# A fused Mamba and mixture-of-experts kernel: lead products three to a block, earlier folds, a last fold in two parts, and a different form of the bias products and of the spreads

**Profile.** One profiled execution on the slowest core, in us unless ns is written; L12 is line 12 of the kernel. 1 busy time (PEld: TensorE's weight loads), 2 busy tenths in 40 slices (PEclk: granted clock), 3 DMA queues, 4 the chain that ended last, 5 costly groups with the idle time before them and its releaser, 6 DMA issues.

```text
span 131.4 us, 2230 instructions; the slowest of 8 cores (130.8 to 131.4 us)
## 1 busy us (share of the span) xinstructions
PE 116.4 (89%) x732; PEld 64.8 (49%) x732; DVE 108.7 (83%) x185; ACT 82.5 (63%) x176; POOL 103.7 (79%) x77
## 2 busy tenths in 40 slices
PE   6779998899989899985599956999999999999990
PEld 6434854434454235422155324599698787434430
DVE  5119987799869999999999999998892289999942
ACT  3138484998865988999684694869991145450000
POOL 5899999989999999999999999999992026650000
PEclk9999999999999999999999999999999999999999
DMA  3999810568888663989731796000000000000004
GB/s 115 193 251 284 341 65 10 160 109 211 276 232 212 228 102 65 267 219 324 207 49 36 195 319 210 2 0 0 5 0 0 0 2 5 0 0 0 0 4 155
DMA packets 5775, 15.94 MB, mean 121 GB/s; under 512 B 586, under 2 KB 1514, under 8 KB 5124
## 3 DMA queue, kind: packets, MB, share of 16 engines
q1 hardware_dynamic: 5764, 15.80, 43.2%
HBM read 11.05 MB, written 0.56 MB: 88 GB/s over the span
## 4 chain that ended last, share of the span: by engine, by line
PE 57%; DVE 21%; issue 8%; ACT 7%; DMA 4%; SPq 1%; DVEq 1%; ACTq 0%
PE ps L1353 12%; PE ps L1303 11%; PE ps L1191 8%; DVE lead L945 7%; PE ps L1134 5%; PE ps L1249 4%; DMA home<-in_ctxT 4%; DVE home L965 4%; DVE ps L965 4%; PE ps L1209 3%; PE ps L1154 3%; ACT ps L780 3%; ACT ps L795 2%; DVE home L971 2%; PE ps L1220 2%
## 5 line engine op out<-in xcount | busy, mean ns | idle before, releaser
L1191 PE MATMUL ps<-diag_a,suffix 128*128 128x512 f32 x64 | 33.6, 626 | 2.7 <-DVE lead L945 1.9
L795 ACT ACTIVATE ps<-dd_own,home 128x255 f32<-128x255 f32 x64 | 27.9, 468 | 3.8 <-DVE home L965 2.1
L669 POOL TENSOR_TENSOR home<-dd_own,b_own 128x1024 f32<-128x1024 f32 x12 | 28.0, 2371 | 0.6 <-DMA dd_own<-dd 0.6
L965 DVE TENSOR_TENSOR_SCAN home<-ps,home 128x512 f32<-128x512 f32 x20 | 24.1, 1214 | 0.0
L677 POOL TENSOR_TENSOR home<-home,c_own 128x1024 f32<-128x1024 f32 x10 | 23.5, 2362 | 0.0
L780 ACT ACTIVATE ps<-ps 128x512 f32<-128x512 f32 x32 | 18.3, 574 | 8.2 <-PE ps L1191 8.2
L945 DVE TENSOR_TENSOR lead<-ps,du_t 128x512 f32<-128x512 f32 x32 | 21.4, 678 | 0.8 <-ACT ps L780 0.6
L1303 PE MATMUL ps<-x,w_down 128*128 128x256 f32 x72 | 17.8, 387 | 0.9 <-DVE lead L945 0.7
L1191 PEld LDWEIGHTS ps<-diag_a,suffix 128*128 128x128 f32 x64 | 10.1, 189 | 13.1 <-issue 12.4
L1353 PE MATMUL ps<-w_up,diag_a 128*128 128x512 f32 x36 | 16.0, 594 | 0.0
L1303 PEld LDWEIGHTS ps<-x,w_down 128*128 128x128 f32 x72 | 13.0, 190 | 3.6 <-issue 2.2
(11 more groups left out here) (139 smaller groups left out, 173.7 us busy)
## 6 DMA issues: line engine op xcount, KB each, us to landing
dd_own<-dd SPq DMA_DIRECT2D x16, 256.0 KB, 5.2
w_down<-in_down_w SPq DMA_DIRECT2D x2, 1152.0 KB, 10.7
home<-in_down_rows SPq DMA_DIRECT2D x1, 2048.0 KB, 8.7
w_up<-in_up_w SPq DMA_DIRECT2D x1, 1280.0 KB
z<-in_xz SPq DMA_DIRECT2D x1, 1024.0 KB, 11.1
w_up<-in_up_w SPq DMA_DIRECT2D x1, 1024.0 KB
home<-in_ctxT SPq DMA_DIRECT2D x2, 256.0 KB, 4.2
x<-in_xT SPq DMA_DIRECT2D x1, 512.0 KB, 8.0
```

The costliest lines, as they stand in the source:

```text
L669: nc.gpsimd.tensor_tensor(block_states(j).rearrange("p (s l) -> p s l", l=HALF), dd_own[:, j % DD_RING, 1, None, :].broadcast_to([P, OWN, ...
L795: nc.scalar.activation(decay_bank(h)[:, k * HALF + 1:(k + 1) * HALF], dd_own[:, j % DD_RING, 0, 1:HALF], ACT.Exp, scale=a_own[:, j, s:s + ...
L965: nc.vector.tensor_tensor_scan(to, decay_bank(h), half_states(h), 0.0, ALU.mult, ALU.add).then_inc(scanned, 1)
L1191: nc.tensor.matmul(ps[:, bank, :], suffix[:, c, t * P:(t + 1) * P], diag_a[:, c, g * GROUP:(g + 1) * GROUP, :].rearrange("p n e -> p (n e) ...
```

**Starting point.**

| | before |
|---|---|
| time, median of 3 runs | 133.16 us (132.93 to 133.16) |
| the profiled execution: time / span | 133.15 us / 131.4 us |
| spans of the 8 cores | 130.8 to 131.4 us |
| granted TensorE clock | 0.998 to 1.000 |
| PE busy | 116.4 us, 89% |
| DVE busy | 108.7 us, 83% |
| POOL busy | 103.7 us, 79% |
| ACT busy | 82.5 us, 63% |
| chain that ended last | PE 57%, DVE 21%, issue 8%, ACT 7% |

**Reference program.**

```python
def step(state, xs):
    d_t, B_t, C_t, u_t = xs
    dA = jnp.exp(d_t[..., None] * A)
    state = state * dA + (d_t * u_t)[..., None] * B_t[:, None, :]
    return (state, jnp.einsum('ben,bn->be', state, C_t))
...
y = y + D[None, :, None] * u
y = y * jax.nn.silu(z)
...
probs = softmax(x @ gate_w.T)
rw, sel = jax.lax.top_k(probs, 2)
combine = zeros.at[arange(T)[:, None], sel].add(rw / rw.sum(-1))
down = einsum('td,ebd->teb', x, wd) + bd[None]
h = gelu(down) * combine[:, :, None]
expert_out = einsum('teb,edb->td', h, wu) + combine @ bu
shared = gelu(x @ ws_d.T + bs_d) @ ws_u.T + bs_u
out = expert_out + shared
...
x = x + tanh(g_xattn[0]) * ssm(ctx_1024, layernorm(x), ...)
x = x + tanh(g_ffn[0]) * ffn(layernorm(x), ...)
```

**Patch.** Lead units: nine before block 0, as before, and then three in each block, so that they are used up in block 7 (before: in block 10). The picks that start chunks 1 and 2, the gates of chunks 0 to 2 and their folds stand at earlier places of the order; gates at halves 12, 18 and 27 instead of 18, 23 and 29. Block 11 is weighed on VectorE too, and GpSimd's order of outers and weighs is another. The pick of chunk 0 is in two parts, and chunk 3's pick goes to another bank. On TensorE the fold of the last chunk is in two parts: states 0 and 1, which the first half of each block holds, and then states 2 and 3; what stands ahead of it and behind it in the order is regrouped. The spreads no longer multiply ones by a diagonal tile that VectorE makes; they take the token column, broadcast, as weights against the identity, in two products. The table of combination weights is laid out so that the transposed columns of token tile 0 stand in rows 0 to 8 and those of tile 1 in rows 32 to 40; both tiles' bias products run on these row groups before the last two up products, which add to them. The transpose of the table stands at up product 11 instead of 16. ScalarE's second residual tile comes after the copy of the reciprocal deviation.

```diff
 W_HALF = WIDE // HALVES
 N_HALVES = N_BLOCKS * HALVES
-WEIGHED_ON_DVE = (5, 8, 15)
+WEIGHED_ON_DVE = (5, 8, 11, 15)
 FIRST_UNITS = 9
-AHEAD = 11
-CATCH_UP = 3
+UNITS_PER_BLOCK = 3
 START_LATE = (2,)
-GATE_AT = {18: 0, 23: 1, 29: 2}
-AFTER_GATE_ON_ACT = {0: ("scan", 22), 1: ("scan", 27), 2: ("scan", 30)}
+GATE_AT = {12: 0, 18: 1, 27: 2}
+AFTER_GATE_ON_ACT = {0: ("scan", 17), 1: ("scan", 21), 2: ("scan", 29)}
 EXPS_AHEAD, DECAYS_AHEAD = 3, 3
 DECAYS_FROM = 3
-Z_AFTER_HALF = {5: "exp_z", 8: "log_z", 10: "sigmoid_z"}
+Z_AFTER_HALF = {3: "exp_z", 5: "log_z", 7: "sigmoid_z"}
 FOLD_FIRST_AT = 13
 DU_ON_PE = {2: 3}
 DU_ON_ACT = {2: 4, 3: 7}
 KEEP_ON_ACT = {0: 1, 4: 2}
 KEEP_LAST_AFTER_SUMS = 6
 SUMS_AT = {0: 6}
-DOWN_BEFORE_FOLD = 5
+PICK_AT = {9: 1, 14: 2}
 DOWN_BEFORE_STATES = 6
-SHARED_LATE = 2
 ROWS_FROM = 22
 FIRST_STEPS = (
     ("delta", 0), ("suffix", 0), ("mean", 0), ("du", 0), ("keep", 0),
...
 def units_until(j):
-    if j == 0:
-        return FIRST_UNITS
-    return min(len(LEADS), AHEAD + 2 * j - max(0, CATCH_UP - j))
+    return min(len(LEADS), FIRST_UNITS + UNITS_PER_BLOCK * j)
...
-        yield from (("multiply", i) for i in range(first, middle))
         if j == 0:
             yield "start", 0
             yield "clear", 2
+        yield from (("multiply", i) for i in range(first, middle))
         if HALVES * j in GATE_AT:
             yield "gate", GATE_AT[HALVES * j]
         if j % BLOCKS == BLOCKS - 1 and j + 1 < N_BLOCKS and j // BLOCKS not in START_LATE:
...
     yield from weighs(0, 2)
     yield from outers(8, 9)
-    yield from weighs(2, 3)
+    yield from weighs(2, 4)
+    yield "gate", 0
     yield from outers(9, 10)
-    yield from weighs(3, 4)
+    yield from weighs(4, 5)
     yield from outers(10, 12)
-    yield from weighs(4, 6)
-    yield "gate", 0
-    yield from outers(12, 13)
-    yield from weighs(6, 7)
-    yield from outers(13, 14)
-    yield from weighs(7, 8)
+    yield from weighs(6, 8)
+    yield from outers(12, 14)
+    yield from weighs(9, 10)
     yield from outers(14, 16)
-    yield from weighs(8, 16)
+    yield from weighs(10, 16)
...
         if m == DU_ON_PE[2]:
             yield "du", 2
-        if (m - 2) % per_chunk == per_chunk - 1 and m > per_chunk + 1:
-            yield "pick", (m - 2) // per_chunk
+        if m in PICK_AT:
+            yield "pick", PICK_AT[m]
         if m == per_chunk:
             yield "sum", m - 1
             yield "du", 3
+            yield "pick_first", 0
+        yield "arg", 2 * m + 1
+        if m == per_chunk:
             yield "pick", 0
-        yield "arg", 2 * m + 1
-        if m != per_chunk:
+        else:
             yield "sum", m - 1
         if m == FOLD_FIRST_AT:
             yield "skip", 0
             yield "fold", 0
-    yield from (("down", (e, 0)) for e in (4, 5, 0, 1))
+    yield from (("down", (e, 0)) for e in (4, 5))
     yield "sum", pairs - 1
+    yield from (("down", (e, 0)) for e in range(4))
     yield "skip", 1
     yield "fold", 1
+    yield from (("down", (e, 0)) for e in (6, 7))
     yield "pick", NW - 1
-    yield from (("down", (e, 0)) for e in (2, 3))
-    yield from (("down", (e, 0)) for e in (6, 7))
-    yield "down", (NX, 0)
-    yield "tokens", 0
-    yield "squares", 0
-    yield from (("down", (e, 1)) for e in range(0, DOWN_BEFORE_FOLD))
-    yield "down", (NX, 1)
+    yield from (("down", (e, 1)) for e in range(0, 8))
+    for c in range(2):
+        yield "down", (NX, c)
+        yield "tokens", c
+        yield "squares", c
     yield "skip", 2
     yield "fold", 2
-    yield from (("down", (e, 1)) for e in range(DOWN_BEFORE_FOLD, 8))
-    yield "tokens", 1
-    yield "squares", 1
-    yield "skip", NW - 1
     yield from (("down", (e, 2)) for e in range(0, DOWN_BEFORE_STATES))
-    yield from (("down", (NX, c)) for c in range(2, SHARED_LATE))
+    yield "down", (NX, 2)
     yield "tokens", 2
     yield "squares", 2
-    yield "fold", NW - 1
-    yield "turn", 0
-    yield "turn", 1
-    yield "turn", 2
-    yield from (("down", (NX, c)) for c in range(SHARED_LATE, NW))
-    yield "tokens", 3
-    yield from (("down", (e, 2)) for e in range(DOWN_BEFORE_STATES, 6))
-    yield "squares", 3
-    yield from (("down", (e, 2)) for e in range(6, 8))
-    yield from (("down", (e, 3)) for e in range(0, 1))
+    yield "skip", NW - 1
+    yield "fold_first", NW - 1
+    yield "fold_last", NW - 1
+    yield from (("turn", c) for c in range(NW - 1))
+    yield "tokens", NW - 1
+    yield "down", (NX, NW - 1)
+    yield "squares", NW - 1
+    yield "turn", NW - 1
     yield "spread", 0
-    yield "turn", 3
-    yield from (("down", (e, 3)) for e in range(1, 3))
+    yield from (("down", (e, 2)) for e in range(DOWN_BEFORE_STATES, 8))
+    yield from (("down", (e, 3)) for e in range(0, 2))
     yield "spread", 1
-    yield from (("down", (e, 3)) for e in range(3, 8))
+    yield from (("down", (e, 3)) for e in range(2, 8))
...
 Y_BANK = 4
-PICK_BANKS = (0, 4, 4, 0)
+PICK_BANKS = (0, 4, 4, 4)
 STAT_BANK, MEAN_BANK = 6, 7
 DOWN_BANKS = (5, 5, 6, 6, 7, 7, 0, 0, 3)
...
 UPS = [(e, t) for e in range(NE) for t in range(TT)]
+COMB_TURNED_AT = 11
 WARM_BANK = 4
...
         share = sb("share", [P, 5, TT, 1])
-        comb = sb("comb", [P, TT, P])
+        comb = sb("comb", [P, TT * (P + BLOCK)])
...
             sp.dma_start(z[:], xz.rearrange("(c p) d -> p c d", p=P)).then_inc(z_loaded, DMA)
-            sp.dma_start(b_up[0:NE, :], up_b).then_inc(up_loaded, DMA)
+            for t in range(TT):
+                sp.dma_start(b_up[t * BLOCK:t * BLOCK + NE, :], up_b).then_inc(up_loaded, DMA)
...
                 act.wait_ge(lead_summed, GROUPS * (c + 1))
                 if c >= 2:
-                    act.wait_ge(picked, c - 1)
+                    act.wait_ge(picked, c)
                 nc.scalar.activation(lead_sum[:, c % 2].rearrange("p (e g) -> p e g", g=GROUPS),
                                      ps[:, LEAD_SUM_BANK, :].rearrange("p (g e) -> p e g", g=GROUPS),
...
             act.wait_ge(norm_spread, 1)
             nc.scalar.activation(shift[:], ps[:, SPREAD_BANK, 0:HALF], ACT.Copy).then_inc(shift_ready, 1)
             keep_residual(0)
-            keep_residual(1)
             act.wait_ge(norm_spread, 2)
             nc.scalar.activation(rstd[:], ps[:, SPREAD_BANK, HALF:2 * HALF], ACT.Copy).then_inc(rstd_ready, 1)
+            keep_residual(1)
             def gelu(e):
...
             def start_states(c, first, last):
-                dve.wait_ge(picked, c + 1)
+                dve.wait_ge(picked, 1 if (c, last) == (0, 1) else c + 2)
                 dve.wait_ge(outer_ready, BLOCKS * c + last)
                 at_start = first_of_states(c)[:, first:last]
                 picks = ps[:, PICK_BANKS[c], HALF:HALF + NS].rearrange("p (j s) -> p j s", s=OWN)
...
             assert norms[0] == NORM_VAR
-            norm(nc.vector.tensor_tensor(diag_t[:, 0], ident[:, None, :].broadcast_to([P, TT, P]), mean_t.broadcast_to([P, TT, P]), ALU.mult))
-            assert norms[0] == NORM_MEAN
             find_best(0, logits)
             first_of_best(0, best)
-            dve.wait_ge(rstd_raised, 1)
-            norm(nc.vector.tensor_tensor(diag_t[:, 1], ident[:, None, :].broadcast_to([P, TT, P]), rstd_t.broadcast_to([P, TT, P]), ALU.mult))
-            assert norms[0] == NORM_STEPS
             settle()
             step(nc.vector.scalar_tensor_tensor(left[:], best[:], -3e38, logits, ALU.mult, ALU.add))
             settle()
             find_best(2, left[:])
             step(nc.vector.tensor_tensor(share[:, 4], found[:, 2], found[:, 0], ALU.subtract))
             settle()
...
                 last.then_inc(lead_summed, 1)
-            def pick_states(c):
+            def pick_states(c, first, last):
                 pe.wait_ge(lead_sum_ready, c + 1)
+                if (c, first) == (0, 1):
+                    pe.wait_ge(h0_ready, 1)
                 if c >= 1:
                     pe.wait_ge(h0_ready, started(c - 1))
-                for r in range(BLOCKS):
+                if c >= 2:
+                    pe.wait_ge(x2_ready, c - 1)
+                for r in range(first, last):
                     last = nc.tensor.matmul(ps[:, PICK_BANKS[c], HALF + r * OWN:HALF + (r + 1) * OWN],
                                             lead_sum[:, c % 2, r * P:(r + 1) * P], pick[:], start=True, stop=True)
                 last.then_inc(picked, 1)
...
                     pe.wait_ge(diag_d_ready, 1)
-                pe.wait_ge(h0_ready, started(NW - 2))
+                pe.wait_ge(h0_ready, started(min(c + 1, NW - 1)))
                 nc.tensor.matmul(ps[:, Y_BANK, 0:HALF], diag_d[:, c, :], u[:, c, HALF:L], start=True, stop=False)
-            def sum_blocks(c):
-
-                last = BLOCKS * (c + 1)
-                if halves_weighed(HALVES * last) > 0:
-                    pe.wait_ge(weighed_dve, halves_weighed(HALVES * last))
-                pe.wait_ge(weighed_pool, weighed_until(last, False))
```

(72 more changed lines are left out.)

**Estimate beforehand.** The prediction took TensorE to carry the chain unbroken from the last lead sum to the end, its last fold waiting for the last weigh. Terms: 0.65 + 0.6 + 0.86 - 0.4 = 1.7 us gained, so 131.5 us; range 130.2 to 133.0.

**Effect.** The kernel now needs 9.8% more time.

The changed kernel takes 146.18 us (145.97 to 146.39) where the kernel before takes 133.16: slower, ratio 1.098, 95% interval [1.095, 1.100]. The forecast was 131.5. In some executions, of whatever kernel, the cores of one die show a lower clock than the others and the time is some per cent longer; the ratios here leave such executions out.

A forecast was written before the change was run, and what follows sets the result against it.

The forecast's parts named there:

- VectorE ends at about 101.9 us, its new waits being 1.2 us: Scan: block 11's two weighs add 2 x 0.69 us, denser lead units 1.2 of waits; fold ends near 103.0, 0.4 lost.
- TensorE's backlog of down products is what delays the last fold: Last fold: begins at 100.64 us, needs 1.93; backlog forward and half folded early leave about 0.95 behind the last weigh.
- 0.65 us gained from the last fold to the token sums: Behind the last fold: with down products out of the way, the token sums' copy starts 2.0 us later, not 2.66.
- 0.6 more from there to the first add: Token sums' copy to first up-product add: 9.6 us, nearly all VectorE steps, gets 0.6 shorter without two diagonal products.
- The two bias products side by side save 0.86 us: End of the up products: bias products of 0.86 and 0.87 us run together on separate rows and banks, 0.86 gained.
- The strongest way to the other side: Scan and end: three units a block overload engines, VectorE 3 to 4 us later, bias products serial: 134.0 us; slower 0.11.

The follow-up runs named there:

- the tail of the change alone: Kernel before with only the split last fold, TensorE's order behind it, new spreads, bias products and table transpose; 133.24 us, ratio 1.000.
- the late wait alone filled: Changed kernel plus six zero products before the shared expert's down product of chunk 0; 142.47 and 142.76 us, in two other executions 147.84 and 150.47.

**Why the prediction was wrong.**

The changed kernel took 146.18 us, the kernel before 133.16, and 131.5 were forecast. The main cause of the 13.0 us is TensorE's granted clock. The change gave TensorE three waits of 1.3, 2.3 and 2.7 us in the middle of the scan; with them the clock fell from 1.00 to 0.50, that is from 2.4 to 1.2 GHz (at the last on all eight cores, at the second on seven, at the first on two), and stayed there for some us each time. The kernel before had no wait above 1.6 us there and kept 0.998 or more. With the three waits filled by products that change nothing, and every dependence kept, the clock stayed at 0.998 or more and the kernel took 137.97 us: the clock is 8.2 of the 13.0 us. The forecast had no term for it; every product was priced at the full clock, and no reason was given.

The Trainium skill, "TensorE: Matmul & The Clock Gate", section "What's actually happening", says that "the default state is throttled, and activity releases the throttle", and that there are two states, half and full clock. The traces agree: short stretches read 1.00 or 0.50, values between, such as 0.69, are stretches that hold a change, and the products added in the waits kept the clock.

Point by point:

- *VectorE ends at about 101.9 us, its new waits being 1.2 us.* Here the prediction failed. The last weigh ended at 114.14 us, and the waits came to 14.9 us, where the new ones were put at 1.2: VectorE waited 9.6 us for exponentials of lead units, 3.8 for the fold of chunk 2 (chunks are counted from 0), 1.0 for a block input of GpSimd and 0.5 for a pick. The prediction did look at this step, but put a number on the waits of a fold and a pick among the lead units without a row to show it. What counts is the dependence: the pick of chunk 2 stood behind the gate of chunk 0, that behind the fold of chunk 0, and the next exponentials behind the pick. With the waits filled and the clock kept, VectorE still ended at 106.51 us, 7.25 later than before, 5.3 of them waits for exponentials. With the first fold put behind the lead units the kernel took 141.31 us, and on a core without an early dip those waits were 2.6 us, but 3.0 us were then spent on waiting for the fold of chunk 1.
- *TensorE's backlog of down products is what delays the last fold; taken forward, and with half of the fold done early, 0.95 us of fold remain behind the last weigh.* Half right. From the last weigh to the end of the last fold it took 3.3 us before and 1.55 after: 1.8 gained. Hardly a fifth of the fold ran early, as it began at 113.78 us, 0.36 ahead of the end of the last weigh; a small product ahead of it had waited 0.8 us for ScalarE. But that backlog was also what kept TensorE at work through VectorE's stretch. With the folds and down products taken forward, TensorE ran dry at 94.6 us and waited 2.7 us; then the fold of chunk 2 took 3.64 us at half the clock instead of 1.93, and VectorE waited 3.8 us for it. The prediction said that TensorE works there without a break, and did not ask what a break would do.
- *0.65 us gained from the last fold to the token sums, 0.6 more from there to the first add.* The second number was right in size (9.6 us became 8.9) and worth nothing, because that path did not set the end. The first was 0.1: the copy starts 2.55 us behind the fold and not 2.66. TensorE set the start of the up products: behind the fold it had eleven down products of 0.43 us (twelve before), the token sums and the spreads. It began the up products 8.3 us after the fold, before it was 8.1, though it had one down product less. With the tail of the change alone, which keeps all twelve, the kernel took 133.24 us against 133.23: there it was 8.75 us, so the new order and the new spreads cost 0.6 us, most of what the fold's sooner end (0.3) and the bias products (0.5) gained.
- *The two bias products side by side save 0.86 us.* The mechanism was right, the size half: they took 1.06 us together instead of 0.86 and 0.87 one by one, which is 0.67 saved, and 0.2 us of it are given back in the two up products behind them (1.93 instead of 1.72), so that 0.46 remain. The Trainium skill, "TensorEngine Tiling (Array Packing)", section "Gotcha 1: PSUM Pressure", has it that different row tiles write to different PSUM banks. These two do, and the trace agrees: 1.06 us for both, where one alone took 0.86.
- *The strongest way to the other side, 134.0 us: VectorE ends 3 to 4 us later than before, and the bias products run one after the other.* These terms make 132.7 to 133.7 us, since 2.6 us of VectorE's delay were in the forecast already. It named the right place (three units a block, the start of chunk 3 waiting for GpSimd's input, which was 1.0 us) and was short by 12 us. About 4 of them are there at the full clock, where VectorE ended 7.25 us later, and 8.2 are the clock.

What is measured for the remaining 4.8 us at the full clock: VectorE's end is 7.25 us later, and 2.1 come back behind the last weigh. Of the 7.25 the waits account for about 6: 5.3 for exponentials where there were 0.2, 1.0 for GpSimd's input, 0.5 for a pick and 1.4 us more to weigh, less some 2 us of old waits; the rest was not traced. That putting the weigh of block 11 on VectorE is the cause was not borne out: with it back on GpSimd the kernel took 146.61 us, TensorE waiting 1.1 us where it had waited 2.7 and then 2.95 for GpSimd, and the clock fell all the same. The 2.1 us are 1.8 up to the end of the last fold, 0.5 in the up products with the bias products, and 0.2 lost between. The 1.8 come for the most part from the shorter backlog, as only 0.36 us of the fold ran early; the split was not tried by itself. Nor was the first fold tried behind the lead units with the waits filled, so what that order alone costs at the full clock is open.

**What to carry to other kernels.**

Before work is taken forward on TensorE, look at what it will do in the stretch that is left empty: a backlog that seems to delay one product may be what holds the clock, and the price of a new wait is not its length but the slow products behind it, on whatever engine waits for those. Draw the whole ring of dependences when a fold or a gate is moved among pipelined units; a pick that stands behind a gate makes the units behind it wait for that gate's fold. And a step that gets shorter counts only if the engine that starts the next stage was waiting for it.

**What the runs showed of the hardware.**

The same program at the same place loses the clock on one core and not on another. In the profiled execution of the changed kernel the wait of 1.3 us was followed by a dip on cores 2 and 4 only, that of 2.3 us on all but core 1, that of 2.7 us on all; the clock fell between 0.5 us ahead of a wait's end and 2.6 us behind it. The stretches at 0.50 had different lengths, in all about 7 us on core 0 (138.2 us) and about 20 on core 2 (144.2 us), and in this way eight cores with equal work ended 6 us apart. Where the early waits had been cut to 0.5 and 0.6 us by repeated products there was no dip on any core, and none behind the 1.8 us for which TensorE waited for x2 of chunk 2 in that kernel.

The length of a wait does not tell by itself whether the clock falls. With block 11 weighed on GpSimd it fell on four cores behind a wait of 1.1 us and some 2 us of mostly small products, before the next wait began. With the late wait alone filled, core 6 waited 2.3 us and kept 1.00. The kernel before waited 1.6 us and kept it; with the first fold behind the lead units a wait of 1.6 us was followed by a fall on five cores and not on three. The kernel before is not safe either: in a later series one core had a mean clock of 0.987 in five of seven executions, which then took 135.05 to 135.65 us instead of 133.4. A wide spread of the cores at equal work, with the mean clock in step, is thus by itself a sign to look for.

Products with an operand of zeros held the clock as well as the others did: with them alone in the late wait, that dip was gone on all eight cores.
